# Paired blocks and full-width selectors in the hyperbolic attention of a two-layer kernel, with a new order of all queues

## What was changed

The ten blocks are paired anew. Units 2 and 3 hold, of each head, queries of block 1 against keys of blocks 0 and 1, and queries of block 3 against keys of blocks 2 and 3; unit 4 holds queries of block 2 against keys of block 2, and of block 0 against block 0. Each unit then needs two score products a head pair, one mask of half the width, one full-width selector product a head (the selector table doubles in columns), and the attention five products a head instead of six, with two more value tables of one kind instead of three. The smallest distances are kept in three columns a head instead of four, combined in two operations instead of three, squared over 48 columns instead of 32 and transposed in three products instead of two. Besides, the lists of the PSUM buffers and the order of the calls of all engines and of the DMA queue are new; some calls go from one engine to another (at the start the normalizations of samples 2 and 3 and the first `split` to GpSimd, sample 0's second normalization to VectorE). The diff is cut to its core; the rest of it is order alone.

```diff
-    "rest": [("w3t", HC * D), ("b_v1", D + 1), ("w_out1", D), ("b_out1", D), ("thresh", 1), ("later", 3 * SLOT)],
-    "rest_bf": [("sel", H * SLOT)],
+    "rest": [("w3t", HC * D), ("b_v1", D + 1), ("w_out1", D), ("b_out1", D), ("thresh", 1), ("later", 2 * SLOT)],
+    "rest_bf": [("sel", H * P)],
...
     diagonal, full = np.where((k <= q)[0:SLOT, 0:SLOT], 0.0, BIG), np.zeros((SLOT, SLOT))
-    c["later"] = np.block([[diagonal, diagonal, full], [full, diagonal, diagonal]]).astype(np.float32)
+    c["later"] = np.block([[full, diagonal], [full, diagonal]]).astype(np.float32)
...
-    sel = np.zeros((P, H, SLOT), np.float32)
+    sel = np.zeros((P, H, P), np.float32)
...
-        v_st = [sb("v_st0", [P, BLK, H, 32]), sb("v_st1", [P, BLK + 3, H, 32])]
-        LOW2, HIGH1, PAIRS = BLK, BLK + 1, BLK + 2
+        v_st = [sb("v_st0", [P, BLK, H, 32]), sb("v_st1", [P, 2 * BLK, H, 32])]
+        PAIRS = slice(BLK, 2 * BLK)
...
-        nmax = [sb(f"nmax{n}", [P, BLK, H]) for n in range(2)]
+        nmax = [sb("nmax0", [P, BLK, H]), sb("nmax1", [P, 3, H])]
...
-        zmin, (zsq, zsr, zd) = sb("zmin", [P, 4 * H]), (sb(n, [P, BLK * H]) for n in ("zsq", "zsr", "zd"))
-        z_ends, z_full, z_c, z_d = (zmin[:, n * H:(n + 1) * H] for n in range(4))
+        zmin, zsq, zsr, zd = (sb(n, [P, 3 * H]) for n in ("zmin", "zsq", "zsr", "zd"))
+        z_full, z_odd, z_even = (zmin[:, n * H:(n + 1) * H] for n in range(3))
...
-                heads, floor = (8, later[:, 0:2 * SLOT]) if n < 4 else (16, later[:, 2 * SLOT:3 * SLOT])
+                heads, floor = (8, later[:]) if n < 4 else (16, later[:, SLOT:2 * SLOT])
...
-                if n < 2:
-                    dst, src = z_full[:, 8 * n:8 * n + 8], z.rearrange("p (h k) -> p h k", k=P)
-                elif n < 4:
-                    dst = zmin[:, 2 * H:4 * H].rearrange("p (c h) -> p h c", c=2)[:, 8 * (n - 2):8 * (n - 1), :]
-                    src = z.rearrange("p (h c k) -> p h c k", c=2, k=SLOT)
+                if n < 4:
+                    dst, src = (z_full if n < 2 else z_odd)[:, 8 * (n % 2):8 * (n % 2) + 8], z.rearrange("p (h k) -> p h k", k=P)
                 else:
-                    dst = z_ends.rearrange("p (v e q) -> p e v q", v=2, e=2)
+                    dst = z_even.rearrange("p (v e q) -> p e v q", v=2, e=2)
                     src = z.rearrange("p (e v q k) -> p e v q k", e=2, v=2, k=SLOT)
                 V.tensor_reduce(out=dst, in_=src, axis=AX_X, op=ALU.min).then_inc(min_taken.sem, 1)
 
             def minima(s):
 
                 dve.wait_ge(min_taken.sem, min_taken.at(s))
-                V.tensor_tensor(z_ends[0:SLOT], z_ends[0:SLOT], z_d[0:SLOT], ALU.min)
-                own(V.tensor_tensor(z_full, z_full, z_c, ALU.min))
-                V.tensor_tensor(z_full[SLOT:P], z_full[SLOT:P], z_d[SLOT:P], ALU.min).then_inc(minima_ready.sem, 1)
+                V.tensor_tensor(z_full[SLOT:P], z_full[SLOT:P], z_odd[SLOT:P], ALU.min)
+                V.tensor_tensor(z_full[0:SLOT], z_full[0:SLOT], z_even[0:SLOT], ALU.min).then_inc(minima_ready.sem, 1)
...
-                G.tensor_copy(v_st[1][0:SLOT, LOW2, :, 0:HD], new[0:SLOT, 1])
-                G.tensor_copy(pairs(v_st[1][0:SLOT, PAIRS])[:, :, :, 0:HD], pairs(new[0:SLOT, 0])).then_inc(vst_ready.sem, 1)
+                G.tensor_copy(pairs(v_st[1][0:SLOT, PAIRS])[:, :, :, :, 0:HD], pairs(new[0:SLOT])).then_inc(vst_ready.sem, 1)
...
+                use("qkv1b", s).wait_drained(act)
                 if s:
                     use("av1", s - 1).wait_full(act)
                 else:
                     act.wait_ge(values1_cleared, 1)
-                pairs = lambda a: a.rearrange("p (j q e) d -> p j q e d", q=2, e=2)[:, :, 1]
-                new = v_new[:, s % 2, 0, 0:D].rearrange("p (h d) -> p h d", d=HD)
-                S.activation(v_st[1][SLOT:P, HIGH1, :, 0:HD], new[SLOT:P], ACT.Copy)
-                S.activation(pairs(v_st[1][SLOT:P, PAIRS])[:, :, :, 0:HD], pairs(new[0:SLOT]), ACT.Copy).then_inc(shifted_ready.sem, 1)
+                pairs = lambda a: a.rearrange("p k (j q e) d -> p k j q e d", q=2, e=2)[:, :, :, 1]
+                new = v_new[:, s % 2, :, 0:D].rearrange("p k (h d) -> p k h d", d=HD)
+                S.activation(pairs(v_st[1][SLOT:P, PAIRS])[:, :, :, :, 0:HD], pairs(new[0:SLOT]), ACT.Copy).then_inc(shifted_ready.sem, 1)
...
                     first, final = p == 0, p == (3 if n < 4 else 7)
                     for e in range(2):
                         if n < 2:
-                            pair, o = 4 * n + p, e * BANK + p * P
-                            scored(0, e, pair, o, 2, block(0, 2), first, final)
-                            last = scored(1, e, pair, o, 3, block(0, 2), first, final)
+                            pair, o, low, high = 4 * n + p, e * BANK + p * P, (2, block(0, 2)), (3, block(0, 2))
                         elif n < 4:
-                            pair, o = 4 * (n - 2) + p, e * BANK + p * P
-                            scored(0, e, pair, o, 2, block(2), first, False)
-                            scored(1, e, pair, o, 3, block(2, 2), first, final)
-                            last = scored(0, e, pair, o + SLOT, 1, block(1), False, final)
+                            pair, o, low, high = 4 * (n - 2) + p, e * BANK + p * P, (1, block(0, 2)), (3, block(2, 2))
                         else:
-                            o = e * BANK + p * SLOT
-                            scored(0, e, p, o, 1, block(0), first, final)
-                            last = scored(1, e, p, o, 0, block(0), first, final)
+                            pair, o, low, high = p, e * BANK + p * SLOT, (2, block(2)), (0, block(0))
+                        scored(0, e, pair, o, *low, first, final)
+                        last = scored(1, e, pair, o, *high, first, final)
...
-                        if n == 4:
-                            head = 8 * (p // 2) + 4 * b + 2 * (p % 2)
-                            last = PE.matmul(u.ap[:, at], sel[:, head:head + 2, :].rearrange("p h k -> p (h k)"), m_t[1][:, 0:P], start=False, stop=(p == 3))
-                            continue
-                        head = 8 * (n % 2) + 4 * b + p
-                        upper = m_t[1][:, P:T]
-                        lower = upper if n < 2 else m_t[1][:, 0:T].rearrange("p (c q) -> p c q", q=SLOT)[:, 0:4:3, :]
-                        PE.matmul(u.ap[halves[0], at], sel[:, head, :], upper, start=False, stop=(p == 3))
-                        out = u.ap[halves[1], at] if n < 2 else u.ap[halves[1], at].rearrange("p (c q) -> p c q", q=SLOT)
-                        last = PE.matmul(out, sel[:, head, :], lower, start=False, stop=(p == 3))
+                        head = 8 * (n % 2) + 4 * b + p if n < 4 else 8 * (p // 2) + 4 * b + 2 * (p % 2)
+                        picks = sel[:, head, :] if n < 4 else sel[:, head:head + 2, :].rearrange("p h k -> p (h k)")[:, SLOT:SLOT + P]
+                        shifts = m_t[1][:, 0:T].rearrange("p (c q) -> p c q", q=SLOT)[:, ((1, 2), (0, 2), (1, 3))[n // 2][0]:((1, 2), (0, 2), (1, 3))[n // 2][1] + 1:(1, 2, 2)[n // 2], :]
+                        last = PE.matmul(u.ap[:, at].rearrange("p (c q) -> p c q", q=SLOT), picks, shifts, start=False, stop=(p == 3))
...
                     for g in range(4):
                         added(g, 0, head(g), unit(v, g), slice(P, T), first=(e == 0))
                     for g in range(4):
-                        added(g, PAIRS, head(g), ends(g)[:, 0:SLOT], slice(SLOT, P))
-                    for g in range(4):
-                        added(g, PAIRS, head(g), ends(g)[:, SLOT:P], slice(0, SLOT))
+                        added(g, 0, head(g), unit(2 + v, g)[:, 0:SLOT], slice(SLOT, P))
                     for g in range(4):
                         added(g, 1, head(g), unit(2 + v, g)[:, SLOT:P], slice(3 * SLOT, T))
                     for g in range(4):
-                        added(g, LOW2, head(g), unit(2 + v, g)[:, 0:SLOT], slice(P, 3 * SLOT))
+                        added(g, BLK + 1, head(g), ends(g)[:, 0:SLOT], slice(P, 3 * SLOT))
                     for g in range(4):
-                        last = added(g, HIGH1, head(g), unit(2 + v, g)[:, 0:SLOT], slice(SLOT, P), final=(e == 1))
+                        last = added(g, BLK, head(g), ends(g)[:, SLOT:P], slice(0, SLOT), final=(e == 1))
...
                 u.wait_free(pe)
-                for k in range(BLK):
-                    last = PE.transpose(u.ap[0:H, k * P:(k + 1) * P], nmax[layer][:, k, :], ident[:])
+                parts_of = ((0, 0), (P, 1)) if layer == 0 else ((P, 2), (0, 1), (SLOT, 0))
+                for o, k in parts_of:
+                    last = PE.transpose(u.ap[0:H, o:o + P], nmax[layer][:, k, :], ident[:])
                 last.then_inc(u.full, 1)
...
+            load("first")
             load("early")
             load_x()
-            load("first")
             load_chunk(0)
             load_chunk(1)
             load_chunk(2)
             load_chunk(3)
```

(290 more changed lines are left out.)

278 lines of the change are left out of this document (133 added, 145 removed), and 33 rows, old and new, of the table BANK_USES.

## What the kernel has to compute

```python
tq, sq = _expmap0_split(q)
tk, sk = _expmap0_split(k)
neg_inner = jnp.einsum('bhie,bhje->bhij', tq, tk) - jnp.einsum('bhid,bhjd->bhij', sq, sk)
dist = jnp.arccosh(jnp.maximum(neg_inner, 1.0 + 1e-07))
scores = -dist ** 2 / np.sqrt(D)
scores = jnp.where(causal[None, None], scores, -jnp.inf)
attn = jax.nn.softmax(scores, axis=-1) * spike_mask
y = jnp.einsum('bhij,bhjd->bhid', attn, v)
```

## Baseline

| | before |
|---|---|
| median of 3 runs | 327.57 us (324.97 to 327.82) |
| profiled execution | 326.51 us, span 324.8 us (slowest core; the cores 318.4 to 324.8) |
| TensorE busy | 254.2 us, 78% |
| VectorE busy | 233.8 us, 72% |
| ScalarE busy | 214.8 us, 66% |
| GpSimd busy | 139.7 us, 43% |
| chain that ended last | TensorE 64%, ScalarE 12%, VectorE 12%, issue 8% |
| first work of TensorE | at 14.60 us, after waiting for GpSimd's normalization of the first tokens |
| chain from 23 to 42 us | nearly all on VectorE |
| chain from 235 to 257 us | nearly all on ScalarE |

### One profiled run, no edit

One profiled execution on the slowest core, in us unless ns is written; L12 is line 12 of the kernel. 1 busy time (PEld: TensorE's weight loads), 2 busy tenths in 40 slices (PEclk: granted clock), 3 DMA queues, 4 the chain that ended last, 5 costly groups with the idle time before them and its releaser, 6 DMA issues.

```text
span 324.8 us, 7664 instructions; the slowest of 8 cores (318.4 to 324.8 us)
## 1 busy us (share of the span) xinstructions
PE 254.2 (78%) x3082; PEld 194.9 (60%) x3082; DVE 233.8 (72%) x475; ACT 214.8 (66%) x315; POOL 139.7 (43%) x183
## 2 busy tenths in 40 slices
PE   0135577688779999976899859979957879999894
PEld 0024445555445778753577757868736767887784
DVE  1979999959857798499887726989997855945011
ACT  0079855772316532599898817978699997997612
POOL 5796627175514824047832407862116032534000
PEclk9995559799858999996999967999995998999999
DMA  7999970563140504405001600700000450000001
GB/s 193 324 297 338 228 188 0 164 122 99 43 131 3 128 2 132 131 20 115 1 2 45 204 15 15 229 20 2 2 3 1 132 147 2 2 2 18 4 1 32
DMA packets 33159, 28.72 MB, mean 88 GB/s; under 512 B 1476, under 2 KB 30692, under 8 KB 32484
## 3 DMA queue, kind: packets, MB, share of 16 engines
q1 hardware_dynamic: 33124, 28.24, 30.6%
HBM read 19.25 MB, written 8.91 MB: 87 GB/s over the span
## 4 chain that ended last, share of the span: by engine, by line
PE 64%; ACT 12%; DVE 12%; issue 8%; DMA 2%; POOL 1%; SPq 0%; ACTq 0%; DVEq 0%; POOLq 0%
PE pav L2214 8%; PE pu L2214 8%; PE pu L2019 6%; PE pu L1986 4%; PE pm L2062 2%; PE pm L2235 2%; PE pu L1997 2%; PE pav L1986 2%; ACT prob L1545 2%; PE pu L1970 2%; PE pm L2116 2%; DMA x<-in_x_own 2%; PE pav L2019 2%; DVE pst L575 2%; PE pm L2154 2%
## 5 line engine op out<-in xcount | busy, mean ns | idle before, releaser
L2019 PE MATMUL pu<-prob,v_st 128*32 128x64 f32 (+2 forms) x960 | 23.8, 258 | 5.8 <-issue 5.1
L1295 POOL TENSOR_TENSOR zs<-zc,zs 128x1024 f32<-128x1024 f32 x9 | 21.8, 2429 | 12.0 <-ACT zc L1609 12.0
L2019 PEld LDWEIGHTS pu<-prob,v_st 128*32 128x32 f32 x960 | 19.6, 116 | 10.1 <-issue 7.0
L1986 PE MATMUL pu<-pack_early,zs 128*128 128x128 f32 x112 | 19.5, 301 | 7.6 <-DVE zs L899 5.8
L675 DVE TENSOR_REDUCE zmin<-zc 128x16 f32<-128x1024 f32 (+1 forms) x20 | 23.6, 1211 | 0.2
L1267 POOL TENSOR_SCALAR_AFFINE_SELECT prob<-prob 128x1024 f32<-128x1024 f32 x8 | 8.7, 1093 | 34.1 <-ACT prob L1545 34.1
L696 DVE TENSOR_REDUCE nmax<-pu 128x4 f32<-128x768 f32 (+1 forms) x20 | 20.1, 1031 | 2.6 <-PE pu L1897 2.4
L1608 ACT ACTIVATE zs<-zc 128x1024 f32<-128x1024 f32 x20 | 20.9, 1045 | 0.1
L1609 ACT ACTIVATE zc<-zc 128x1024 f32<-128x1024 f32 x20 | 20.8, 1041 | 0.0
L1651 ACT ACTIVATE zs<-zs 128x1024 f32<-128x1024 f32 x20 | 20.5, 1045 | 0.1
L1545 ACT ACTIVATE prob<-pu 128x1024 f32<-128x1024 f32 x17 | 16.9, 1029 | 4.1 <-PE pu L1970 4.0
(11 more groups left out here) (320 smaller groups left out, 773.7 us busy)
## 6 DMA issues: line engine op xcount, KB each, us to landing
scr<-parts SPq DMA_DIRECT2D x16, 192.0 KB, 2.5
scr<-parts SPq DMA_DIRECT2D x8, 384.0 KB, 3.1
zc<-in_x_all SPq DMA_DIRECT2D x2, 1024.0 KB, 13.1
zs<-in_x_all SPq DMA_DIRECT2D x2, 1024.0 KB, 15.6
scr<-parts SPq DMA_DIRECT2D x16, 128.0 KB, 2.9
q_st<-scr SPq DMA_DIRECT2D x8, 256.0 KB, 4.5
k_st<-scr SPq DMA_DIRECT2D x8, 256.0 KB, 5.8
q_st<-scr SPq DMA_DIRECT2D x4, 512.0 KB, 5.1
```

What stands on the lines that cost most here:

```text
L1295: G.tensor_tensor(zs[:, c], zc[:, c], zs[:, c], ALU.add).then_inc(sum_done[n], 1)
L1986: PE.matmul(u.ap[:, o + p * P:o + (p + 1) * P], zs[:, n * UNIT + o + p * P:n * UNIT + o + (p + 1) * P], ident[:], start=(p == 0), stop=Fal ...
L2019: return PE.matmul(u.ap[32 * g:32 * g + 32, v * BANK + queries.start:v * BANK + queries.stop], strip(k, h), src, start=first, stop=final)
```

## Expected

After about 160 us TensorE was taken to bound the kernel, ScalarE around 235 to 257 us. TensorE's 8 us counted as 6, an even start and 3 us from fewer stalls led to 318.5 us, range 310 to 327.

## Measured

New time over old: 0.952, so faster.

| | before | after |
|---|---|---|
| median | 326.75 us (324.97 to 327.82) | 312.47 us (309.85 to 316.34) |
| ratio, 95% interval | | 0.952 (0.945 to 0.960) |
| profiled execution | 326.51 us, span 324.8 | 309.85 us, span 308.1 |
| TensorE busy, slowest core | 254.2 us | 236.6 us |
| VectorE / ScalarE busy | 233.8 / 214.8 us | 229.5 / 213.2 us |

What follows compares the result with a forecast made beforehand.

Steps and rivals of the forecast that it cites:

- The selectors' term: Hyperbolic layer on TensorE: full-width selectors save 0.22 us (0.93 to 0.71) in each of 32 banks, 7.0 us.
- The attention term: Attention products on TensorE: 16 of 96 per sample fall away, at most 0.28 us per sample, 1 us in all.
- The discount: Hyperbolic layer: of 8 us saved on TensorE only 6 count, part lying behind ScalarE around 235 to 257 us.
- The start: Start of the kernel: transposes perhaps 2 us later, against 2 to 3 us of VectorE work given to GpSimd; taken as even.
- The late first transposes: Start: a large pack loaded ahead of the first tokens brings the first transposes, begun at 14.60 us, perhaps 2 us later.
- 3 us from fewer stalls after 160 us: After about 160 us: the new queue order gives 3 us, as TensorE stands idle 22 of those 165 us.

Runs made afterwards that it cites:

- run 2: Not a run's label: in "along the whole run 2 us ahead" the 2 counts us, for the new structure alone against the kernel before, ratio 0.9685.

## Review

### Why the prediction was right in its direction and too small in its sizes

**The main cause.** The new structure of the hyperbolic layer gives two thirds of the gain: with it alone, all queues in the old order, the kernel took 0.9685 of the time before (315.9 us beside 327.3, by the ratio 10.3 us less); with the new order alone 0.9837 (322.2 us, 5.3 us less); with both 0.952 (312.5 us, 15.7 less). Within the structure it is the width of the selector products: with the changed kernel's selectors cut into halves again and nothing else touched, it went from 0.952 to 0.975 of the time before, 7.5 us. A bank is four transposes and the selectors behind them. At half width the distance from bank to bank was 0.93 us, at full width it is 0.66. These lines of the kernel before have a half-width bank's first selector product, and a full-width bank's first weight load and product:

```profile
300.38 0.24 PE L1997 MATMUL pav<-m_t,pack_rest_bf 128*64 128x128 bf16 x1
301.11 0.32 PEld L1992 LDWEIGHTS pu<-m_t,pack_rest_bf 128*128 128x128 bf16 x4
301.22 0.39 PE L1992 MATMUL pu<-m_t,pack_rest_bf 128*128 128x128 bf16 x4
```

The full-width weights load 0.11 us ahead of their product. The half-width ones load only when their product starts, at 300.38, after the weight loading has stood idle for 0.17 us. The half-width products themselves ran side by side, eight in 0.41 us where four full ones take 0.39. The loss lies at the changes between 128 and 64 columns: from the last transpose's start to the first selector's took 0.20 us instead of 0.11, from the last selector's to the next transpose's 0.15 instead of 0.06, and the rest, 0.08 us, is in the spacing of the products on either side. So the cause is the change of shape and hardly the number of products. That is read from the traces, since each run that changed the width changed the number too. The Trainium skill, "TensorEngine Tiling (Array Packing)", section "Key Properties", says that changing the tiling mode drains TensorE; the 0.17 us, there with 64 columns and gone with 128, agree.

**The selectors' term, 7.0 us for 32 banks.** Right mechanism, size short. It took 0.71 us for a full-width bank from the one row at hand, but that bank followed a half-width one. In a run of full-width banks it is 0.66 to 0.67, so the term is at most 32 times 0.27, 8.6 us on TensorE. It is at most that, because a bank behind or in front of other work saves less where that work has another shape too.

**The attention term, 1 us.** Half of the true size: the stretch of 96 products that it was worked out from is half of a sample's attention, not all of it. It went from 1.69 to 1.47 us, and eight times 0.22 is 1.8 us. Beside this there are idle times within the attention that wait for nothing that the profile shows. Of the kernel before and of the one with the structure alone, each on its slowest core, the first sample's attention and the product behind it:

```profile
183.82 1.97 PE L2019 MATMUL pu<-prob,v_st 128*32 128x128 f32 x103
190.18 2.93 PE L2019 MATMUL pu<-prob,v_st 128*32 128x128 f32 x89 [4.39 <-issue]
193.05 1.03 PE L1970 MATMUL pu<-q_st,k_st 128*128 128x128 bf16 x8
...
184.66 2.75 PE L2001 MATMUL pu<-prob,v_st 128*32 128x128 f32 x150
190.37 0.38 PE L2001 MATMUL pu<-prob,v_st 128*32 128x64 f32 x10 [2.96 <-issue]
190.68 1.03 PE L1958 MATMUL pu<-q_st,k_st 128*128 128x128 bf16 x8
```

Behind the idle 4.39 us the granted clock of this core is at the lower of its two levels, 1.2 GHz (0.62 of full speed in the mean from 188 to 192 us and 0.50 from 192 to 196, after 1.00 from 184 to 188), so the products behind it are slow as well. In the median of the cores the first sample's attention took 7.9 us before and 5.1 with the structure alone, and the last sample's attention, which before stood idle for 0.7 to 1.1 us in its middle, 4.5 and 2.8. With these, TensorE spent 5.3 us less on the four attentions, not 1.8. The smaller number of products is not the reason: in the kernel before with full-width selectors in two more of its five units, and still 192 attention products a sample, the last attention ran through on all eight cores:

```profile
300.42 3.31 PE L2021 MATMUL pu<-prob,v_st 128*32 128x128 f32 x192 [0.75 <-ACTq L1666]
```

With the new order alone it was the other way round: no idle in the first attention on six of eight cores, but some in the last on all. What causes these idle times stays open.

**The discount, 8 us on TensorE counted as 6, since ScalarE bounds 235 to 257 us.** This step was too large, though not wrong in kind. ScalarE is busy there for 21.57 of 22 us. The stretch from one of its copies to another, of the kernel before and then with the structure alone:

```profile
235.00:257.00 22.00, 14.93 (x258) 11.70 (x256) 18.51 (x35) 21.57 (x33) 6.50 (x12) 0.84 0.03 8
...
233.42 0.38 ACT L1513 ACTIVATE xn_t<-pm 128x256 f32<-128x256 f32 x1
258.14 0.59 ACT L1520 ACTIVATE o_t<-pu 128x512 f32<-128x512 f32 x1
...
227.75 0.38 ACT L1506 ACTIVATE xn_t<-pm 128x256 f32<-128x256 f32 x1
252.78 0.59 ACT L1513 ACTIVATE o_t<-pu 128x512 f32<-128x512 f32 x1
```

It takes 24.7 us before and 25.0 with the structure alone, so TensorE's saving inside it is indeed lost. But only 3 of the 32 half-width banks and one sample's attention lie in it, an estimated 1.3 us, because the other banks come before and behind. In the median of the cores the structure alone was 6.4 us ahead where this stretch begins and 6.1 where it ends, and along the whole run 2 us ahead at the layer-0 output of sample 2 (170.1 to 168.2 us), 5 at that of sample 3, 8 at the last sample's selectors and 11 at the end of the last attention. The sum that this leaves, 8.6 and 1.8 less 1.3, is 9.1 us; measured were 10.3, with 8.2 to 12.4 as interval. How much of the idle times in the attention also reached the end, no run shows. A share of the chain that lies on ScalarE is not the share of the gain that gets lost; what counts is how much of the saved work lies in that stretch.

**The start, taken as even.** Up to the first window scores it nearly was (47.4 us beside 48.3). But behind them the new order puts layer 0 ahead, by 2.4 us at the output of the first sample (86.3 to 83.9) and 5.2 at that of the second (124.3 to 119.1). Compared with the structure alone in the old order, the changed kernel is 4.7 us ahead at 119 us and 4.6 us ahead at the end, so there all that the order gives is gained in the first 120 us. Part of it can be seen on core 5. Before:

```profile
88.85 1.05 PE L2154 MATMUL pm<-prob_l,rv_st 128*32 128x256 f32 x4
...
93.60 1.10 PE L2116 MATMUL pm<-pack_first 96*128 96x256 f32 x4 [1.66 <-DVE pack_first L718]
...
95.49 2.57 PE L2190 MATMUL pm<-pack_near,xn_t 128*128 128x385 f32 x4 [0.56 <-ACT xn_t L1513]
```

After:

```profile
78.83 1.02 PE L2136 MATMUL pm<-prob_l,rv_st 128*32 128x256 f32 x4 [0.40 <-ACT prob_l L1619]
...
88.32 2.04 PE L2098 MATMUL pm<-pack_first 96*128 96x256 f32 x4 [0.79 <-DVE pack_first L715]
...
91.36 2.91 PE L2172 MATMUL pm<-pack_near,xn_t 128*128 128x385 f32 x4 [0.57 <-ACT xn_t L1505]
```

The latent attention of the second sample stood on the way to layer 1's first projection and now runs 10 us sooner, between two batches of window scores, and the wait for VectorE's latent projections is halved (1.66 to 0.79 us). That these moves make the lead is argued from the timelines; no run puts them back alone.

**The late first transposes, 2 us from the pack loaded first.** They did come later, 21.9 instead of 18.8 us for the projection behind them, but not for that reason. With that pack, a transfer of weights, put back behind the tokens the kernel took 311.7 us, no different from 312.5, and the projection came at 21.6. The normalization that they wait for had moved to VectorE and stands there behind the first chunk's statistics of all tokens (read from the trace). And the 3 us did not matter: the first window scores began at 47.4 instead of 48.3 us.

**3 us from fewer stalls after 160 us.** With the new structure nothing came from there: the lead of 4.7 us that the new order had at 119 us it still had, as 4.6, at the end. With the old structure the same order lost its lead of 4.2 us by the first selectors, where it stood 2.0 behind, and gained 3.8 between 170 us and the end. So where the order pays depends on the structure. With the feed-forward output of sample 2 put back behind the third layer of sample 3, the last stretch was 1.2 us longer, yet no change of the kernel's time could be told (0.950 and 0.952 of before). What the prediction had for the order, 3 us, against 5.3 measured, had the right sign. The place that it named for it does not hold in the changed kernel, so that it came near is partly luck.

So 318.5 us was 6 us too high: 4.3 us from the structure (10.3 measured against 6), of which 2.4 are sizes on TensorE (10.4 instead of 8), and 2.3 from the order (5.3 against 3).

### What to carry to other kernels

Count the changes of tile shape in TensorE's queue, not only the products: where short products of 128 columns alternate with products of 64, each group paid 0.27 us here, and a layout that lets both halves share one product took it away. Look for the idle just in front of the first weight load of another shape, and read the price from a run of equal shapes, not from the first one after a change. Where another engine bounds a stretch, count the saved work that lies in that stretch, not the stretch's share of the chain. A long queue order is judged by milestones along the run, core by core: they show where a lead is gained, kept or given back, which neither the end time nor the busy shares do. One execution's milestones can be off by 2 us from another's.

### What the runs showed of the hardware beyond what was expected

Two products of 64 output rows each run side by side (they start at 298.30 and 298.31 us in the kernel before), but a bank of them costs 0.27 us more than one of full-width products: 0.09 on the way in, 0.09 on the way back and 0.08 in the spacing around, which together is more than half of the time of the selectors themselves (0.41 us). And a VectorE operation on 16 columns can take 2.37 us in place of 0.17 if it falls on a long addition of GpSimd. This showed on all eight cores in one order of the queues with the old structure. It showed at the same operations on one or two cores of eight with the changed kernel's first pack moved back, its selectors halved or its last stretch as before.
